# Splitting two of twelve value blocks of a chunk into fp32r products, and moving one quadrant from ScalarE to DMA

## What was changed

The last two of the twelve value blocks of each chunk are no longer one fp32 product each, but three fp32r products (high by high, high by low, low by high). ScalarE copies the 512 columns of `cols_of` of these blocks, rounded, to `probs_hi`, which has one buffer, and VectorE writes the remainder over `cols_of` in place; the values are split in the same way once, at the beginning. ScalarE moves one quadrant of a chunk instead of two, and DMA moves seven instead of six. Besides, `xt_sb` and `query_lo` share their memory, the output is written over `x_sb`, `summed_t` has one buffer instead of two, and the weight lies in a part of `cols_of`. The load of the transposed rows moves to another place in the queue.

```diff
+    SPLIT = 2
+    PLAIN = BLOCKS - SPLIT
...
-    ACT_MOVES = ((1, 0), (3, 2))
-    DMA_MOVES = ((0, 2), (2, 0), (1, 3), (3, 1), (0, 3), (2, 1))
+    ACT_MOVES = ((1, 0),)
+    DMA_MOVES = ((0, 2), (2, 0), (1, 3), (3, 1), (0, 3), (2, 1), (3, 2))
...
+        def twice(name, shape):
+
+            at = nc.sbuf_base
+            plain = sb(name, shape, F32)
+            return plain, nc.alloc_sbuf_tensor_at(f"{name}_r", shape, F32R, offset=at)
...
-        values_sb = sb("values_sb", [P, CHUNKS, BLOCKS, P], F32)
+        values_sb, values_lo = twice("values", [P, CHUNKS, BLOCKS, P])
+
+        values_hi = sb("values_hi", [P, CHUNKS, SPLIT, P], F32R)
+        probs_hi = sb("probs_hi", [P, 8, SPLIT * Q], F32R)
         ring = sb("ring", [P, SLOTS, 2, CHUNK], I32)
-        cols_of = sb("cols_of", [P, TURNED, 2, 4, PART], F32)
+        cols_of, cols_lo = twice("cols_of", [P, TURNED, 2, 4, PART])
         query_hi = sb("query_hi", [P, 2, 2 * P], F32R)
-        query_lo = sb("query_lo", [P, 2, 2 * P], F32R)
-        weight_sb = sb("weight_sb", [P, P], F32)
+        xt_sb, query_lo = twice("query_lo", [P, 2, 2 * P])
         identity = sb("identity", [P, P], F32)
-        xt_sb = sb("xt_sb", [P, 2, 2 * P], F32)
         x_sb = sb("x_sb", [P, 2, 2, P], F32)
-        out_sb = sb("out_sb", [P, 2, 2, P], F32)
-        summed_t = sb("summed_t", [P, 2, 2 * P], F32)
+        summed_t = sb("summed_t", [P, 2 * P], F32)
...
+        weight_sb = cols_of[:, TURNED - 1, 0, 0, :P]
...
+        def split_columns(cols, k):
+            return cols[:, k % TURNED, :, :, PLAIN * Q :].rearrange("p t a m -> p (t a) m")
...
+                if p >= 2:
+                    sp.wait_ge(scores_made, UNITS * (p - 1))
+                sp.dma_start(xt_sb[:, p % 2, :], x_t[:, p * 2 * P : (p + 1) * 2 * P]).then_inc(xt_landed[p % 2], 16)
...
             def load_x(p):
+                if p >= 2:
+                    sp.wait_ge(out_stored[p % 2], 16 * (p // 2))
...
-            sp.wait_ge(query_ready, 1)
-            load_xt(2)
...
+                if c == 0 and p + 2 < PAIRS:
+                    load_xt(p + 2)
                 if c == 1 and p >= 2:
-                    sp.wait_ge(y_ready, p - 1)
                     load_x(p)
-                if c == CHUNKS - 1 and p + 3 < PAIRS:
-                    sp.wait_ge(query_ready, p + 2)
-                    load_xt(p + 3)
...
-                    probs = cols_of[:, k % TURNED, :, :, b * Q : (b + 1) * Q].rearrange("p t a m -> p (t a) m")
-                    last = pe.matmul(sum_ps[p % 2][:, 0, :], values_sb[:, k % CHUNKS, b, :], probs,
-                                     start=q == 0 and b == 0, stop=q == STEPS - 1 and b == BLOCKS - 1)
+                    to = sum_ps[p % 2][:, 0, :]
+                    first, end = q == 0 and b == 0, q == STEPS - 1 and b == BLOCKS - 1
+                    if b < PLAIN:
+                        probs = cols_of[:, k % TURNED, :, :, b * Q : (b + 1) * Q].rearrange("p t a m -> p (t a) m")
+                        last = pe.matmul(to, values_sb[:, k % CHUNKS, b, :], probs, start=first, stop=end)
+                        continue
+                    if b == PLAIN:
+                        pe.wait_ge(probs_ready, k + 1)
+                        if k < CHUNKS:
+                            pe.wait_ge(values_ready, k + 1)
+                    n = b - PLAIN
+                    v_hi = values_hi[:, k % CHUNKS, n, :]
+                    v_lo = values_lo[:, k % CHUNKS, b, :]
+                    p_hi = probs_hi[:, :, n * Q : (n + 1) * Q]
+                    p_lo = split_columns(cols_lo, k)[:, :, n * Q : (n + 1) * Q]
+                    pe.matmul(to, v_hi, p_hi, start=first, stop=False)
+                    pe.matmul(to, v_hi, p_lo, start=False, stop=False)
+                    last = pe.matmul(to, v_lo, p_hi, start=False, stop=end)
...
+            def values_high(i):
+                act.wait_ge(values_landed[i], 16 * 4)
+                nc.scalar.activation(values_hi[:, i, :, :], values_sb[:, i, PLAIN:, :],
+                                     ACT.Copy).then_inc(values_hi_ready, 1)
+
+            def probs_high(k):
+                if by_dma(k):
+                    act.wait_ge(moved[k % TURNED], moves_landed(k))
+                act.wait_ge(pool_moved, k + 1)
+                act.wait_ge(act_moved, k + 1)
+                if k in HELPED:
+                    act.wait_ge(dve_moved, HELPED.index(k) + 1)
+                if k:
+                    act.wait_ge(steps_summed, CHUNK_STEPS * k)
+                nc.scalar.activation(probs_hi[:, :, :], split_columns(cols_of, k), ACT.Copy).then_inc(probs_hi_ready, 1)
...
                 exp(g)
+                if g % 2 and g >= 3:
+                    if g // 2 <= CHUNKS:
+                        values_high(g // 2 - 1)
+                    probs_high(g // 2 - 1)
                 if g + UNITS < ALL_UNITS:
                     mask(g + UNITS)
                 if g % 2 == 0 and g:
                     move(g // 2 - 1)
             move(ALL_CHUNKS - 1)
+            probs_high(ALL_CHUNKS - 1)
...
+            def values_low(i):
+                dve.wait_ge(values_hi_ready, i + 1)
+                nc.vector.tensor_tensor(values_lo[:, i, PLAIN:, :], values_sb[:, i, PLAIN:, :],
+                                        values_hi[:, i, :, :].bitcast(F32), ALU.subtract).then_inc(values_ready, 1)
+
+            def probs_low(k):
+                dve.wait_ge(probs_hi_ready, k + 1)
+                nc.vector.tensor_tensor(split_columns(cols_lo, k), split_columns(cols_of, k),
+                                        probs_hi[:, :, :].bitcast(F32), ALU.subtract).then_inc(probs_ready, 1)
+
             def copy_sum(p):
                 dve.wait_ge(steps_summed, STEPS * (p + 1))
-                if p >= 2:
-                    dve.wait_ge(turned_back, p - 1)
-                nc.vector.tensor_copy(summed_t[:, p % 2, :], sum_ps[p % 2][:, 0, :]).then_inc(sum_copied, 1)
+                if p:
+                    dve.wait_ge(turned_back, p)
+                nc.vector.tensor_copy(summed_t[:, :], sum_ps[p % 2][:, 0, :]).then_inc(sum_copied, 1)
...
+                if g % 2 == 0 and g >= 4:
+                    if g // 2 - 2 < CHUNKS:
+                        values_low(g // 2 - 2)
+                    probs_low(g // 2 - 2)
...
+            probs_low(ALL_CHUNKS - 2)
             norm(PAIRS - 2)
+            probs_low(ALL_CHUNKS - 1)
...
-                    pool.wait_ge(scores_made, UNITS * (p - 1))
```

More of the change, by code:

```diff
@@ L146, in gnn_attention_norm @@
         turned_back = sem("turned_back")
+        values_hi_ready = sem("values_hi_ready")
+        values_ready = sem("values_ready")
+        probs_hi_ready = sem("probs_hi_ready")
+        probs_ready = sem("probs_ready")
         denom_ready = sem("denom_ready")
@@ L181, in load_xt @@
             def load_xt(p):
-                sp.dma_start(xt_sb[:, p % 2, :],
-                             x_t[:, p * 2 * P : (p + 1) * 2 * P]).then_inc(xt_landed[p % 2], 16)
+                if p >= 2:
+                    sp.wait_ge(scores_made, UNITS * (p - 1))
+                sp.dma_start(xt_sb[:, p % 2, :], x_t[:, p * 2 * P : (p + 1) * 2 * P]).then_inc(xt_landed[p % 2], 16)
             def load_x(p):
+                if p >= 2:
+                    sp.wait_ge(out_stored[p % 2], 16 * (p // 2))
                 sp.dma_start(x_sb[:, p % 2, :, :], rows_of(x, p)).then_inc(x_landed[p % 2], 16)
@@ L210, in store @@
                 sp.wait_ge(normed, p + 1)
-                sp.dma_start(rows_of(out, p), out_sb[:, p % 2, :, :]).then_inc(out_stored[p % 2], 16)
-            sp.dma_start(weight_sb[:, :], weight_t).then_inc(weight_landed, 16)
+                sp.dma_start(rows_of(out, p), x_sb[:, p % 2, :, :]).then_inc(out_stored[p % 2], 16)
+            sp.dma_start(weight_sb, weight_t).then_inc(weight_landed, 16)
             load_inputs(0)
@@ L257, in make_keys @@
                     pe.wait_ge(keys_ready, h - 1)
-                pe.matmul(sum_ps[h % 2][:, :, :].rearrange("p a n -> p (a n)"), weight_sb[:, :],
+                pe.matmul(sum_ps[h % 2][:, :, :].rearrange("p a n -> p (a n)"), weight_sb,
                           inputs[:, h * GROUP : (h + 1) * GROUP],
@@ L304, in turn_back @@
                     last = pe.transpose(sum_ps[p % 2][:, 1, t * P : (t + 1) * P],
-                                        summed_t[:, p % 2, t * P : (t + 1) * P], identity[:, :])
+                                        summed_t[:, t * P : (t + 1) * P], identity[:, :])
                 last.then_inc(turned_back, 1)
@@ L432, in add_rows @@
                 dve.wait_ge(x_landed[i], 16 * (p // 2 + 1))
-                if p >= 2:
-                    dve.wait_ge(out_stored[i], 16 * (p // 2))
                 for t in range(2):
                     last = nc.vector.scalar_tensor_tensor(
-                        out_sb[:, i, t, :], sum_ps[i][:, 1, t * P : (t + 1) * P], inv_denom[:, i, t : t + 1],
```

(10 more changed lines are left out.)

## The computation

```python
anchor_adj = jnp.einsum('md,de,ne->mn', xx_anchor, weight, input)
scores = jnp.where(adj > 0, anchor_adj, NEG_PAD)
atten = jax.nn.softmax(scores / TEMPERATURE, axis=1)
y = x + atten @ input            # xx_anchor is x
m = jnp.mean(y, axis=-1, keepdims=True)
v = jnp.var(y, axis=-1, keepdims=True)
out = (y - m) / jnp.sqrt(v + eps)
```

## Where the time went without the edit

| | |
|---|---|
| median of 3 runs | 951.3 us (950.98 to 951.74) |
| the profiled execution | 951.05 us, span 949.2 us |
| granted TensorE clock, mean | 0.992 |
| TensorE matmul busy | 920.5 us (97%) |
| weight loads busy | 771.9 us (81%) |
| VectorE busy | 744.4 us (78%) |
| ScalarE busy | 752.5 us (79%) |
| GpSimd busy | 684.9 us (72%) |
| share of the chain that ended last | TensorE 94%, DMA 2%, VectorE 1%, ScalarE 0% |

### One profiled run, no edit

One profiled execution on the slowest core, in us unless ns is written; L12 is line 12 of the kernel. 1 busy time (PEld: TensorE's weight loads), 2 busy tenths in 40 slices (PEclk: granted clock), 3 DMA queues, 4 the chain that ended last, 5 costly groups with the idle time before them and its releaser, 6 DMA issues.

```text
span 949.2 us, 12481 instructions
## 1 busy us (share of the span) xinstructions
PE 920.5 (97%) x4104; PEld 771.9 (81%) x4104; DVE 744.4 (78%) x910; ACT 752.5 (79%) x786; POOL 684.9 (72%) x878
## 2 busy tenths in 40 slices
PE   7869999999999999999999999999999999999986
PEld 4558888888888888888888888888888888888875
DVE  4867788878877888788788778887887788878874
ACT  4786797797977977978879779779797797797872
POOL 0575867876878678768777786787687867876775
PEclk9989999999999999999999999999999999999999
DMA  9995776877778768768777787687777777876632
GB/s 364 320 258 184 241 259 207 270 223 255 224 250 255 236 209 277 237 229 247 236 255 234 231 256 257 210 269 220 259 223 249 253 237 213 272 238 224 216 78 53
DMA packets 91536, 223.76 MB, mean 236 GB/s; under 512 B 13584, under 2 KB 65616, under 8 KB 91472
## 3 DMA queue, kind: packets, MB, share of 16 engines
q1 hardware_dynamic: 90448, 219.83, 72.1%
q0 software_dynamic: 1024, 3.15, 1.4%
HBM read 163.64 MB, written 3.15 MB: 176 GB/s over the span
## 4 chain that ended last, share of the span: by engine, by line
PE 94%; DMA 2%; DVE 1%; issue 1%; SPq 1%; ACT 0%; POOLq 0%; DVEq 0%; POOL 0%
PE sum_ps L297 51%; PE score_ps L278 14%; PE score_ps L276 14%; PE score_ps L277 14%; DMA cols_of<-ring 2%; PE sum_ps L258 1%; PE sum_ps L304 1%; DVE ring L389 1%; SPq L207 1%; DVE ring L404 1%; DMA ring<-inputs_t_dram 0%; ACT ring L349 0%; ACT cols_of L358 0%; DVE exp_bias L399 0%; POOLq L75 0%
## 5 line engine op out<-in xcount | busy, mean ns | idle before, releaser
L525 POOL COPY cols_of<-ring 32x768 f32<-32x768 f32 x758 | 625.4, 825 | 217.3 <-DVE ring L404 186.0
L297 PE MATMUL sum_ps<-cols_of,values_sb 128*128 128x256 f32 x2304 | 587.1, 379 | 10.6 <-DMA cols_of<-ring 5.8
L297 PEld LDWEIGHTS sum_ps<-cols_of,values_sb 128*128 128x128 f32 x2304 | 435.3, 189 | 92.0 <-issue 6.3
L349 ACT ACTIVATE ring<-ring,exp_bias 128x1536 f32<-128x1536 f32 x192 | 301.7, 1572 | 154.1 <-DVE exp_bias L399 151.7
L404 DVE STREAM_TRANSPOSE ring<-ring 128x1536 f32<-128x1536 f32 x192 | 339.7, 1769 | 83.0 <-ACT ring L349 82.8
L389 DVE CUSTOM_DVE_ANT_0 ring<-score_ps,ring 128x1536 f32<-128x1536 f32 x192 | 333.4, 1736 | 46.1 <-PE score_ps L278 46.0
L276 PE MATMUL score_ps<-keys_hi,query_hi 128*128 128x512 f32 x576 | 328.7, 571 | 6.1 <-DVE unit_max L389 6.1
L342 ACT ACTIVATE ring<-ring 128x1536 f32<-128x1536 int32 x192 | 282.4, 1472 | 6.3 <-DMA ring<-adj_dram 6.3
L278 PE MATMUL score_ps<-keys_hi,query_lo 128*128 128x512 f32 x576 | 228.1, 396 | 0.0
L277 PE MATMUL score_ps<-keys_lo,query_hi 128*128 128x512 f32 x576 | 226.4, 393 | 0.0
L358 ACT ACTIVATE cols_of<-ring 32x768 f32<-32x768 f32 x197 | 165.9, 842 | 6.5 <-DVE ring L404 3.1
(11 more groups left out here) (24 smaller groups left out, 123.1 us busy)
## 6 DMA issues: line engine op xcount, KB each, us to landing
ring<-adj_dram SPq DMA_DIRECT2D x178, 768.0 KB, 5.8
cols_of<-ring SPq DMA_DIRECT2D x571, 96.0 KB, 2.2
ring<-adj_dram SPq DMA_DIRECT2D x7, 1536.0 KB, 18.2
ring<-inputs_t_dram SPq DMA_DIRECT2D x4, 768.0 KB, 11.4
xt_sb<-x_t_dram SPq DMA_DIRECT2D x24, 128.0 KB, 5.9
values_sb<-values_dram POOLq DMA_DIRECT2D x16, 192.0 KB, 16.2
x_sb<-x_dram SPq DMA_DIRECT2D x24, 128.0 KB, 6.1
out_dram<-out_sb SPq DMA_DIRECT2D x24, 128.0 KB, 6.1
```

Of the source, the lines that this page charges most:

```text
L297: last = pe.matmul(sum_ps[p % 2][:, 0, :], values_sb[:, k % CHUNKS, b, :], probs, start=q == 0 and b == 0, stop=q == STEPS - 1 and b == BL ...
L349: nc.scalar.activation(unit(g), unit(g), ACT.Exp, bias=exp_bias[:, p % 3, t : t + 1], scale=SCALE, accum_out=unit_sum[:, p % 3, t, c : c + ...
L525: last = nc.gpsimd.tensor_copy(turned(k, a, c), quadrant(k, a, c))
```

## Measured

The kernel now needs 41.0% more time.

The kernel after takes 1341.7 us (1340.0 to 1343.5, four runs) against 951.5 us, a ratio of 1.410 (95% interval 1.408 to 1.412): 390 us slower, nearly four times the forecast loss.

A forecast was written before the change was run, and what follows sets the result against it. TensorE bounds the kernel, with 94% of the chain of waits; a new loop through its fifth step makes a chunk 10.6 us against 9.4, 89 x 1.2 = 107 us slower. Predicted 1052 us, between 1025 and 1085.

The forecast's parts named there:

- forecast loss: Whole kernel: 10.6 us a chunk against 9.4 before, over 89 of 96 chunks, 107 us slower.
- the cause's first link: ScalarE, single-buffered `probs_hi`: copy for chunk k waits until TensorE finishes chunk k-1, released 0.38 us after the chunk's start.
- 7.5 us against a need at 6.2: Release, copy, mask, exp, turn, masking of unit 2k+12 and hand-overs end at 7.5 us; TensorE's fifth step is there at 6.2.
- The wait that was priced: TensorE's fifth step in a chunk waits 1.3 us for the masking of unit 2k+12.
- forecast at 0.14 us each: Split value blocks on TensorE: each 256-column product takes 0.14 us, so two blocks go from 0.85 to about 0.84 us.
- the case that the masking is never late: Copy released early, masking ends before the fifth step: only cheaper products count, 19 us gained, 932 us; faster 0.07.
- The late fifth step: TensorE's fifth step waits 1.3 us for masking; some 89 of 96 chunks lose 1.2 us each.
- what was held to lie off the path: VectorE's added subtraction, the copy taken from ScalarE and the seventh move lie off the deciding loop.

## Looking back

### Why the prediction was wrong

The prediction said 1052 us, 1025 to 1085; the time is 1341.7 us. The direction and the cause's first link, a copy on ScalarE that waits for TensorE, were right; the wait that decides and the size were not. Besides, the prediction's own terms, 951 before and 107 lost, add up to 1058, not 1052.

**The main cause.** The new copy of the probabilities waits on ScalarE until TensorE has ended the chunk before, and in ScalarE's program it stands ahead of a mask that TensorE's second step of a chunk depends on. ScalarE works in order, so TensorE's own progress holds back what TensorE needs next. With the mask issued ahead of the copy, and nothing else changed, the kernel took 973.4 us: 368 of the 390 us are that order. With this wait alone put into the kernel before, no product split, it took 1237.3 us, 287 us more; with the same wait one place later, behind the mask, 981.0 us.

The Trainium skill, page "TensorE: Matmul & The Clock Gate", section "Architectural detail: the array is 16× 32×32, not 1× 128×128", states that ScalarE and VectorE are strictly first in, first out. The trace after agrees: the mask starts at 645.39, right behind the copy that was released at 644.85, though the load of its adjacency had landed at 626.39, 19 us earlier.

**The step that failed: which wait ends last.** While TensorE multiplies chunk k, each unit ahead (two to a chunk) passes through four operations: mask and exp on ScalarE, the masking of its scores and the turn of its 32x32 blocks on VectorE. The prediction followed the release through mask, exp, turn and masking of unit 2k+12 to TensorE's fifth step, 7.5 us against a need at 6.2. It named the mask of unit 2k+11 as held back, and counted it only as time that the exp behind it loses. The shorter loop through that very mask was not drawn: copy 0.63 us, mask 1.46, masking of unit 2k+11 1.76, and the second step of TensorE, which needs it at 1.55 us, gets it at 4.25. Three operations against a need at 1.55 us are worse than five against 6.2. That wait stands in the trace as 2.54 us in each chunk, 235.6 us in all.

The wait that was priced, 1.3 us at the fifth step, does not stand in the kernel after at all. The masking of unit 2k+12 ends 7.53 us after the chunk's start, as forecast (650.38 + 1.72 against 644.57). But the turn ahead of it had stood behind the masking of unit 2k+11, so that the 7.5 us agree in part by luck. And TensorE, held at its second step, comes to its fifth only 10.46 us after the start.

**The term that was missing: the clock.** The prediction priced a wait by its own length. Behind each 2.54 us wait TensorE ran some 3.5 us at a granted clock of 0.51, its 1.2 GHz level, so that the mean fell from 0.992 to 0.878. From the mean clock alone, 1337.9 x 0.122 - 949.2 x 0.008 = 156 us is an estimate of what that cost. With twenty filler products put into the wait on TensorE the mean clock was 0.993, the second step came as late as before, and the kernel took 1232.9 us, 109 us less. A chunk went from 13.61 to 12.02 us, 1.59 us for the clock; times 90 that is 143 us. It was not gained in full, because once in a pair another wait, for the fifth step, appeared in its place (13.57 in place of 12.02 us, 22 times: 34 us). The wait put alone into the kernel before shows the same price without any filler: of two chunks with the same late second step, the one whose clock stayed at 1.00 took 11.55 us, the one with a slow stretch 13.19.

The Trainium skill, page "TensorE: Matmul & The Clock Gate", section "What's actually happening", says that the throttled state is the default and activity releases it. The rows agree: TensorE fell to half after it had been idle and rose again while it worked.

**The sum.** Of the 13.61 us of a chunk, 9.19 are the undisturbed chunk with split products (9.34 before), 2.83 the late second step at full clock (12.02 - 9.19), and 1.59 the clock. Over some 90 chunks that still have scores ahead this makes 255 us for the late step and 143 for the clock, less 13 by the products: 385 of the 390 us.

**The split products.** Their cost was forecast at 0.14 us each, between 0.11 by streaming and 0.19 by the weight load. They start 0.12 us apart (timeline of the kernel after), so the weight loads of 0.19 us are hidden:

```profile
643.85 0.28 PE L327 MATMUL sum_ps<-probs_hi,values_hi 128*128 128x256 f32 x1
...
643.97 0.28 PE L328 MATMUL sum_ps<-cols_of_r,values_hi 128*128 128x256 f32 x1
...
644.09 0.28 PE L329 MATMUL sum_ps<-probs_hi,values_r 128*128 128x256 f32 x1
```

The two blocks take 0.72 us in place of 0.85. That is 0.13 us x 96 = 13 us, of the size of the 19 us that the prediction gave for the case that the masking is never late; the waits bury it. The Trainium skill, page "FP8 and Floating Point Precision", section "TensorE Precision Notes", says that a true fp32 product makes four passes. The rows come near it: 0.43 us for a 256-column block in fp32 is 3.6 times the 0.12 us of one fp32r product.

**The late fifth step, and what was held to lie off the path.** The prediction laid a late fifth step on every chunk. It exists once the second step is no longer held, or the clock no longer falls, but in one chunk of four, where the first exp of a pair waits for its bias as well. With the same wait put behind the mask in the kernel before, the kernel took 29 us more, some 23 of them by this step; with the mask ahead of the copy in the kernel after, 22 us are left net. That VectorE's new subtraction and the seventh move lie off the path was not tried by itself; both were in place when the mask put ahead gave 973.4 us.

**Not tried.** A second buffer for the copied probabilities, which would loosen the wait itself, was not run; that it would bring the 13 us out is argued, not shown.

### What to carry to other kernels

A wait in an in-order engine holds back everything behind it in the queue: list each instruction behind it, and for each the consumer and the time at which that consumer needs it; the one with the least slack decides, not the longest chain. Put a wait on the bottleneck engine's progress behind whatever feeds that engine: moving one mask ahead of the copy took 368 us off. And price an idle stretch of TensorE by the granted clock of the stretch behind it too, which here added over 100 us to some 250 us of late second steps.

### What the runs showed of the hardware

- A wait of 2.54 us in every chunk of 13.6 us was followed by about 3.5 us at a granted clock of 0.51, which cost 1.59 us. With waits of 1.93 us a slow stretch cost as much, 1.64 us, but came in fewer chunks (48 slow stretches in the run against 94, mean clock 0.931 against 0.878). Filler products in the wait kept the clock at 1.00.
- A 128x128 weight load that takes 0.19 us in the records does not limit fp32r products of 256 columns, which start 0.12 us apart.
